# The deep third of a last layer by Strassen's algorithm: seven block products for eight, on a TensorE-bound tower of five layers

## The chip, the cores and the metric

One Trainium2 chip, all 8 cores, each with 256 of the 2048 rows of the input and all of the weights. There is no exchange between cores. The metric is the device time in microseconds of the slowest core; a program is run several times, and the median counts.

## The reference

```python
linear_out = x @ linear_w + linear_b
deep_out = silu(x @ deep1_w + deep1_b)
deep_out = silu(deep_out @ deep2_w + deep2_b)
cross_term = x * (x @ cross_w.T) + cross_b
cross_out = cross_term @ proj_w + proj_b
combined = concatenate([linear_out, deep_out, cross_out], axis=-1)      # 2048 x 3072
combined = (combined - bn_mean) * rsqrt(bn_var + BN_EPS) * bn_gamma + bn_beta
out = silu(combined @ out_w + out_b)                                    # out_w: 3072 x 1024
out = (out - mean(out)) * rsqrt(var(out) + LN_EPS) * ln_gamma + ln_beta # along the row
```

x is 2048 x 1024, all five inner weights are 1024 x 1024, everything is float32.

## The kernel before

**Precision by splitting.** TensorE works on `float32r`, a shortened float32. So each operand is split in two: ScalarE copies it to `float32r` (hi), VectorE subtracts the copy from the original (lo), and a product is made of three matmuls: hi by hi, hi by lo, lo by hi.

**Weights.** They come as a stream of 64 chunks of 128 x 1024 float32 (512 KB), loaded by SyncE's queue into `w_raw`, a ring of 6. `split_hi(c)` (ScalarE, L436) and `split_lo(c)` (VectorE, L540) write chunk c into `w_split`, also a ring of 6. ScalarE's copy waits until TensorE has used chunk c - 6; a load into a slot of `w_raw` waits until VectorE has split what was there.

**Five inner layers.** `LAYERS` are deep1, cross, deep2, proj and linear, 8 tiles each: tile t makes 128 output features for the 256 rows, with weights stationary, in bank t % 8 of PSUM. After it ScalarE and VectorE add the two halves of the result (`tile_low`, `tile_total`), apply Silu or batch norm, and split it for the next layer (`tile_hi`, `tile_lo`). In the same loop over tiles each engine also splits chunk t + 5. The last layer's operands are `deep_norm`, `proj_norm` and `lin_norm` (which lies in `h1_split`, `h_split` in rows of the trace).

**The last layer.** Its contraction has 24 blocks q of 128: 8 deep, 8 proj, 8 linear, one chunk of 128 x 1024 each (chunks 40 to 63). Here activations are stationary (128 x 128, for each of the two groups r of 128 rows) and weights move in 512 columns. `z_step` makes for a chunk 2 row groups x 2 column halves x 3 matmuls = 12, into four banks. These are L383, L385 (hi by hi, hi by lo) and L388 (lo by hi). The first 18 chunks are taken in this way. The last `TAIL` = 6 are taken bank by bank, so that ScalarE's Silu and VectorE's norm of a finished piece run under the matmuls of the next. The fourth bank (`WHOLE`) is stopped ahead of the tail; its quarter is finished in two pieces of 256 columns in other banks, to which `add_base` adds what the fourth bank holds and the bias. TensorE runs a queue written in program order, as do the others; every dependence is a semaphore, and there is no scheduler.

Of the kernel before, what the change touches and what calls it, by code (L numbers as in the profile page):

```python
# [16 lines left out]
P = 128  # L17
ROWS, D = 2048, 1024
R = ROWS // CORES
RT = R // P  # L20
# [8 lines left out]
CHUNKS = TILES + 3 * K  # L29
# [20 lines left out]
Z_PIECES = ((0, 0, 512, 0), (0, 512, 1024, 1), (1, 0, 512, 2), (1, 512, 768, 4), (1, 768, 1024, 5))  # L50


WHOLE = (1, 512, 1024, 3)
# [31 lines left out]

def rec_tower(nc, x_t, stream, params, rows, out):
    ctx = ExitStack()
    with ctx:  # L88
# [12 lines left out]
        lin_norm = h1_split  # L101
        dest = {"deep1": h1_split, "cross": cross_split, "deep2": deep_norm,
# [3 lines left out]
        x_raw = sb("x_raw", [P, K, R])  # L106
        w_raw = sb("w_raw", [P, RAW, D])
# [3 lines left out]
        x_prod = sb("x_prod", [P, RING, R])  # L111
        silu_out = sb("silu_out", [P, RING, R])
        vals = sb("vals", [P, RING, R])
        base = x_prod[:, 0:N // R, :].rearrange("p a r -> p (a r)")
# [28 lines left out]
        w_ready = sem("w_ready")  # L143
        chunk_done = sem("chunk_done")
# [71 lines left out]

        def silu_count(layer, m):
            return ("deep1", "deep2").index(layer) * K + m + 1
# [8 lines left out]
        TOTALLED = ("deep1", "cross", "deep2")  # L227

# [29 lines left out]
        @block.sync  # L258
        def _(sp):
            def load_x(i):  # L260
                lo, hi = X_PIECES[i]
                sp.dma_start(x_raw[:, lo:hi, :], x_t[lo:hi].rearrange("k p r -> p k r")).then_inc(x_loaded[i], 16)

            def lead_source(i):

                c, lo, hi = LEAD[i]
                if c % 2:
                    pair = stream[WIDE + lo // (2 * P):WIDE + hi // (2 * P), :, c // 2 * 2 * P:(c // 2 + 1) * 2 * P]
                    return pair.rearrange("m p n -> p m n")
# [12 lines left out]
            for c in range(K, CHUNKS):  # L282

                sp.wait_ge(w_ready, split_count(c - RAW))
                sp.dma_start(w_raw[:, c % RAW, :], stream[c]).then_inc(w_loaded[c % RAW], 16)
# [8 lines left out]
        def _(pe):  # L294
# [82 lines left out]
            def z_step(q, pieces, first=0, stops=(3 * K - 1,), joins=False):  # L377
# [3 lines left out]
                w_hi_part, w_lo_part = (w_split[:, (TILES + q) % SPLIT, h, :] for h in range(2))  # L381
                for p in pieces:
                    nc.tensor.matmul(z_out(p), hi, w_hi_part[:, p[1]:p[2]], start=q == first, stop=False,  # L383
                                     skip_group_check=joins)
                    nc.tensor.matmul(z_out(p), hi, w_lo_part[:, p[1]:p[2]], start=False, stop=False,  # L385
                                     skip_group_check=joins)
# [5 lines left out]


            wait_bank_read(pe, TILES - BANKS + max(p[3] for p in Z_PIECES))
            for q in range(tail):
                if q % K == 0:

                    pe.wait_ge(act_ready, K * (LAYERS.index(NORMED[q // K]) + 1))
                pe.wait_ge(w_ready, split_count(TILES + q))
                for r in range(RT):  # L400
                    last = z_step(q, main_pieces(r))
                last.then_inc(chunk_done, 1)

            pe.wait_ge(w_ready, split_count(TILES + tail))
            for piece in Z_PIECES[3:]:
                last = z_step(tail, [piece], tail, stops=(tail,))
            last.then_inc(pieces_begun, 1)
            for i, piece in enumerate(Z_PIECES):
                joins = piece not in Z_MAIN
                if joins:  # L410
                    pe.wait_ge(pieces_based, i - 2)
                for q in range(tail + joins, 3 * K):
                    if i == 0:
                        pe.wait_ge(w_ready, split_count(TILES + q))
                    last = z_step(q, [piece], joins=joins)
                last.then_inc(z_done, 1)
# [3 lines left out]
        def _(act):  # L420
# [9 lines left out]
            def split_hi(c):  # L430
# [3 lines left out]
                act.wait_ge(w_loaded[c % RAW], 16 * ((c - K) // RAW + 1))  # L434
                wait_chunk_used(act, c - SPLIT)
                nc.scalar.activation(w_split[:, c % SPLIT, 0, :], w_raw[:, c % RAW, :], ACT.Copy).then_inc(w_hi, 1)  # L436
# [56 lines left out]
            def tile_hi(t):  # L493
                layer, m = layer_of(t)
                wait_value(act, t)
                nc.scalar.activation(dest[layer][:, m, 0, :], vals[:, t % RING, :], ACT.Copy).then_inc(val_hi, 1)

            split_hi(K)
            for t in range(TILES):
# [6 lines left out]
                tile_value(t)  # L506
            tile_hi(TILES - 1)
# [15 lines left out]
        def _(dve):  # L523
# [11 lines left out]
            def split_lo(c):  # L535
                if c >= CHUNKS:
                    return

                dve.wait_ge(w_hi, split_count(c))
                nc.vector.tensor_tensor(w_split[:, c % SPLIT, 1, :], w_raw[:, c % RAW, :],  # L540
                                        w_split[:, c % SPLIT, 0, :].bitcast(F32), ALU.subtract).then_inc(w_ready, 1)
# [32 lines left out]
            def tile_norm(t):  # L574

                layer, m = layer_of(t)
                if layer == "deep2":
# [4 lines left out]
                    dve.wait_ge(act_ready, t - RING + 1)  # L582
                    at = bn_column(layer, m)
                    nc.vector.tensor_scalar(vals[:, t % RING, :], silu_out[:, t % RING, :], scale[:, at:at + 1],
                                            shift[:, at:at + 1], ALU.mult, ALU.add).then_inc(norm_ready, 1)

            def tile_lo(t):
# [3 lines left out]
                nc.vector.tensor_tensor(dest[layer][:, m, 1, :], vals[:, t % RING, :],  # L591
                                        dest[layer][:, m, 0, :].bitcast(F32), ALU.subtract).then_inc(act_ready, 1)

            split_lo(K)
            for t in range(TILES):
# [5 lines left out]
                tile_norm(t)  # L601
            tile_lo(TILES - 1)
            for c in range(TILES + AHEAD, CHUNKS):
                split_lo(c)

            def add_out_bias(i):
                piece = Z_PIECES[i]
                dve.wait_ge(z_done, i + 1)
                nc.vector.tensor_tensor(z_out(piece), z_out(piece), out_bias[:, piece[1]:piece[2]],
                                        ALU.add).then_inc(z_biased, 1)  # L610

            def add_base():

                dve.wait_ge(cross_ready, K)
                wait_chunk_used(dve, TILES + 3 * K - TAIL - 1)
                nc.vector.tensor_tensor(base, z_out(WHOLE), out_bias[:, WHOLE[1]:WHOLE[2]],
                                        ALU.add).then_inc(base_ready, 1)
                dve.wait_ge(base_ready, 1)
                dve.wait_ge(pieces_begun, 1)
                for piece in Z_PIECES[3:]:  # L620
                    _, lo, hi, _ = piece
                    nc.vector.tensor_tensor(z_out(piece), z_out(piece), base[:, lo - WHOLE[1]:hi - WHOLE[1]],
# [37 lines left out]
            dve.wait_ge(ln_loaded, 48)  # L660
# [102 lines left out]
```

## Time and profile before

| | |
|---|---|
| median of 3 runs | 194.73 us (194.38 to 194.84) |
| profiled execution, its own time | 194.18 us |
| its span on the slowest core (first to last instruction) | 192.3 us |
| spans of the eight cores | 190.7 to 192.3 us |
| mean granted TensorE clock of the cores | 0.988 to 0.996 |
| matmuls | 974 |
| moved by DMA | 37.47 MB |

The span is the recorded core's, from first to last instruction; the time holds some 1.9 us more around it. Busy time is what the records of an engine cover. Rows of matmuls overlap, since one starts before the last has ended, so the price of a matmul is read from the distance of starts.

### The profile page before, as it was taken

To read this page: it belongs to the slowest core of one execution; us is meant where nothing else is said; L and a number is where in the kernel's file an instruction comes from. 1 tells how busy PE (TensorE), PEld (TensorE's weight loads), DVE (VectorE), ACT (ScalarE), POOL (GpSimd) and SP (SyncE) were. 2 spreads that over 40 slices of the span, in tenths; PEclk is the share of its full clock that TensorE was granted. 3 is DMA by queue.
4 is the path that set the end of the run, shared out by engine and by line. 5 is a ranking of instruction groups with operands and counts; after the bars stand their busy time and mean duration, and the time that the engine had idled before them with its cause. 6 is when DMAs were issued, how large, how long until landed. Compare 5 with 4: busy or idle time off the path is not lost.

```text
span 192.2 us, 2703 instructions; the slowest of 8 cores (190.7 to 192.3 us)
## 1 busy us (share of the span) xinstructions
PE 184.1 (96%) x974; PEld 159.3 (83%) x974; DVE 129.5 (67%) x202; ACT 111.5 (58%) x192; POOL 13.3 (7%) x24
## 2 busy tenths in 40 slices
PE   7999999999999999999999999999999999999950
PEld 7888888888888888888888888888888888888850
DVE  2276659769999777879987677843554345463684
ACT  5374569879899667689856755744334433421120
POOL 0000239700000000000000000000000000000310
PEclk9999999999999999999999999999999999999995
DMA  4999999898887665566986566588665560000023
GB/s 110 231 297 297 323 285 298 264 364 255 217 229 229 230 211 167 170 213 175 226 302 211 199 207 194 162 268 260 214 193 173 199 205 0 0 0 0 3 109 109
DMA packets 13885, 37.47 MB, mean 195 GB/s; under 512 B 1440, under 2 KB 5024, under 8 KB 13872
## 3 DMA queue, kind: packets, MB, share of 16 engines
q1 hardware_dynamic: 13408, 35.66, 60.4%
q0 software_dynamic: 464, 1.64, 2.5%
q8 instruction: 8, 0.13, 0.3%
q14 instruction: 5, 0.04, 0.1%
HBM read 36.25 MB, written 1.05 MB: 194 GB/s over the span
## 4 chain that ended last, share of the span: by engine, by line
PE 96%; DVE 1%; DVEq 0%; issue 0%; ACT 0%
PE bank L366 31%; PE bank L370 16%; PE bank L383 11%; PE bank L388 11%; PE bank L385 11%; PE bank L297 8%; PE bank L302 4%; PE bank L315 3%; DVE bank L647 0%; DVEq L88 0%; DVE y L656 0%; DVE stats L630 0%; ACT bank L519 0%; DVE mv L635 0%; DVE ones L543 0%
## 5 line engine op out<-in xcount | busy, mean ns | idle before, releaser
L540 DVE TENSOR_TENSOR w_split<-w_raw,w_split 128x1024 fp32r<-128x1024 f32 x56 | 68.5, 1224 | 35.6 <-ACT w_split L436 35.6
L436 ACT ACTIVATE w_split<-w_raw 128x1024 fp32r<-128x1024 f32 x56 | 58.8, 1052 | 29.5 <-PE bank L388 28.1
L366 PE MATMUL bank<-x_split,w_split 128*128 128x512 f32 x128 | 32.1, 393 | 0.1
L366 PEld LDWEIGHTS bank<-x_split,w_split 128*128 128x128 f32 x128 | 23.0, 189 | 4.5 <-ACT w_split L436 0.4
L297 PE MATMUL bank<-x_split,w_split 128*128 128x512 f32 x64 | 19.1, 398 | 0.0
L370 PEld LDWEIGHTS bank<-x_split,w_split 128*128 128x128 f32 x128 | 17.5, 190 | 1.2
L370 PE MATMUL bank<-x_split,w_split 128*128 128x256 f32 x128 | 17.8, 282 | 0.0
L366 PE MATMUL bank<-h_split,w_split 128*128 128x512 f32 x64 | 16.0, 392 | 0.0
L366 PE MATMUL bank<-cross_split,w_split 128*128 128x512 f32 x64 | 16.0, 392 | 0.0
L532 DVE TENSOR_TENSOR w_split<-w_raw,w_split 128x512 fp32r<-128x512 f32 (+1 forms) x17 | 11.0, 661 | 7.3 <-ACT w_split L428 7.2
L428 ACT ACTIVATE w_split<-w_raw 128x512 fp32r<-128x512 f32 (+1 forms) x17 | 10.3, 607 | 7.0 <-DMA w_raw<-stream 6.7
L462 ACT ACTIVATE lows<-bank,shift,scale 128x256 f32<-128x256 f32 x16 | 9.0, 560 | 9.3 <-PE bank L370 9.3
L385 PE MATMUL bank<-w_split,h_split 128*128 128x512 f32 (+1 forms) x38 | 13.5, 356 | 0.0
L383 PE MATMUL bank<-w_split,h_split 128*128 128x512 f32 (+1 forms) x38 | 13.5, 356 | 0.0
L366 PEld LDWEIGHTS bank<-h_split,w_split 128*128 128x128 f32 x64 | 11.5, 189 | 2.0
L366 PEld LDWEIGHTS bank<-cross_split,w_split 128*128 128x128 f32 x64 | 11.5, 189 | 2.1
L388 PE MATMUL bank<-w_split,h_split 128*128 128x512 f32 (+1 forms) x38 | 12.9, 355 | 0.0
L297 PEld LDWEIGHTS bank<-x_split,w_split 128*128 128x128 f32 x64 | 11.2, 189 | 1.9 <-ACT w_split L428 0.2
L385 PE MATMUL bank<-w_split,deep_norm 128*128 128x512 f32 x32 | 12.5, 389 | 0.0
L383 PE MATMUL bank<-w_split,deep_norm 128*128 128x512 f32 x32 | 12.5, 389 | 0.0
L383 PE MATMUL bank<-w_split,proj_norm 128*128 128x512 f32 x32 | 12.4, 389 | 0.0
L385 PE MATMUL bank<-w_split,proj_norm 128*128 128x512 f32 x32 | 12.4, 389 | 0.0
(74 smaller groups left out, 262.8 us busy)
## 6 DMA issues: line engine op xcount, KB each, us to landing
w_raw<-stream SPq DMA_DIRECT2D x56, 512.0 KB, 4.8
w_raw<-stream SPq DMA_DIRECT2D x15, 256.0 KB, 8.6
x_raw<-x_t SPq DMA_DIRECT2D x8, 128.0 KB, 7.2
out<-y SPq DMA_DIRECT2D x3, 256.0 KB, 2.3
out_bias<-rows POOLq DMA_DIRECT2D x1, 512.0 KB, 5.7
ln_gamma<-rows POOLq DMA_DIRECT2D x1, 512.0 KB, 7.4
ln_beta<-rows POOLq DMA_DIRECT2D x1, 512.0 KB, 10.9
w_raw<-stream SPq DMA_DIRECT2D x2, 128.0 KB, 2.4
```

The source lines that it names most:

```text
L297: return nc.tensor.matmul(bank[:, b, :], w, act[:, k, :, :].rearrange("p h r -> p (h r)"), start=k == 0, stop=k == K - 1)
L302: return nc.tensor.matmul(bank[:, b, 0:R], w, act[:, k, 0, :], start=False, stop=False)
L366: nc.tensor.matmul(bank[:, t % BANKS, :], hi[:, k, :], source[layer][:, k, :, :].rearrange("p h r -> p (h r)"), start=k == 0, stop=False)
L370: last = nc.tensor.matmul(bank[:, t % BANKS, 0:R], lo[:, k, :], source[layer][:, k, 0, :], start=False, stop=k == K - 1)
L383: nc.tensor.matmul(z_out(p), hi, w_hi_part[:, p[1]:p[2]], start=q == first, stop=False, skip_group_check=joins)
L385: nc.tensor.matmul(z_out(p), hi, w_lo_part[:, p[1]:p[2]], start=False, stop=False, skip_group_check=joins)
L388: last = nc.tensor.matmul(z_out(p), lo, w_hi_part[:, p[1]:p[2]], start=False, stop=q in stops or p is WHOLE and q == tail - 1, skip_group_ ...
L428: nc.scalar.activation(lead(w_split[:, :, 0, :], i), lead(w_raw, i), ACT.Copy).then_inc(w_hi, 1)
L436: nc.scalar.activation(w_split[:, c % SPLIT, 0, :], w_raw[:, c % RAW, :], ACT.Copy).then_inc(w_hi, 1)
L462: done = nc.scalar.activation(low, part, ACT.Identity, bias=shift[:, at:at + 1], scale=scale[:, at:at + 1])
L532: nc.vector.tensor_tensor(lead(w_split[:, :, 1, :], i), lead(w_raw, i), lead(w_split[:, :, 0, :], i).bitcast(F32), ALU.subtract).then_inc( ...
L540: nc.vector.tensor_tensor(w_split[:, c % SPLIT, 1, :], w_raw[:, c % RAW, :], w_split[:, c % SPLIT, 0, :].bitcast(F32), ALU.subtract).then_ ...
```

## The change

The deep third of the last layer is a product of a 256 x 1024 matrix (two row groups by two groups of four blocks) with a 1024 x 1024 one (two groups of four blocks by two column halves). It is now made by Strassen's algorithm in Winograd's form. For block j (0 to 3) with its partner j + 4, the operands are A11, A12, A21, A22 (row group by block) and B11, B12, B21, B22 (block by column half). In place of eight block products there are seven, each of three matmuls, each into a bank of its own in which the four pairs add up.

- **Chunks.** The last layer has 32 chunks now (40 to 71), of 24 loads. A pair has four: `left` (B11 and B21; 6 matmuls, P1 and P2), `corner` (B22 alone, 512 columns; 3 matmuls, P3), `T1T3` (6, P5 and P7) and `T2T4` (6, P6 and P4). T1T3 and T2T4 are split from sums that VectorE makes in place in `w_raw` (`sum_weights`, four of 512 columns, right behind the corner's split). Two proj chunks of 12 matmuls follow each pair ("two whole chunks behind each pair"), and the 8 linear chunks come last. A pair is loaded by two DMAs with rows of 2 KB (left halves of both blocks, then right halves).
- **Activations.** VectorE writes deep2's values into `x_raw` (`deep_vals`) and keeps them there, makes four sums of four blocks in place (`sum_blocks`, one each at tiles 25 to 28), and both engines split the eight result blocks at tiles 33 and 35 (`split_sums_hi`, `split_sums_lo`) into `sums_split`, which lies in `cross_split`.
- **Bases.** P2, P3 and P4 lie in the banks where the other two thirds go on adding. What P1, P5, P6 and P7 bring to each quarter is added by VectorE into `bases` (`form_bases`, seven adds of 512 columns, in a chain), behind the split of chunk 67. The tail waits for it (`products_done`), since its two short pieces use the banks of P7 and P6. Where the pieces' bias was added, the base with the bias in it is added.

The weights' order in memory, the inner layers' matmuls and the tail's are as before.

```diff
+PRODUCT_BANK = {"P1": 0, "P2": 1, "P3": 2, "P5": 3, "P7": 4, "P6": 5, "P4": 6}
+def z_chunks():
+    raw, others = 0, list(range(K, 3 * K))
+    for j in range(PAIRS):
+        for part, of in (("left", raw), ("corner", raw + 1), ("T1T3", raw + 1), ("T2T4", raw)):
+            yield part, j, of
+        raw += 2
+        for _ in range(2):
+            yield "whole", others.pop(0), raw
+            raw += 1
+    for q in others:
+        yield "whole", q, raw
+        raw += 1
...
+                sp.wait_ge(w_ready, split_count(last_split_of(c - RAW)))
...
+                nc.tensor.matmul(to, hi, w_hi_part, start=j == 0, stop=False)
+                nc.tensor.matmul(to, hi, w_lo_part, start=False, stop=False)
+                return nc.tensor.matmul(to, lo, w_hi_part, start=False, stop=alone and j == PAIRS - 1)
+
+            def products(part, j, c):
+                if part == "left":
+                    product("P1", j, c, deep_norm, j, 0, 0)
+                    return product("P2", j, c, deep_norm, j + K // 2, 0, 1)
+                if part == "corner":
+                    return product("P3", j, c, sums_split, j + K // 2, 0, 1)
+                if part == "T1T3":
+                    product("P5", j, c, sums_split, j + K // 2, 1, 0)
+                    return product("P7", j, c, sums_split, j, 1, 1)
+                product("P6", j, c, sums_split, j, 0, 0)
+                return product("P4", j, c, deep_norm, j + K // 2, 1, 1)
...
+            pe.wait_ge(products_done, 1)
...
+                if part_of(c) == "T1T3":
+                    act.wait_ge(w_summed, 4 * Z_CHUNKS[c - TILES][1] + 2)
+                if part_of(c) == "T2T4":
+                    act.wait_ge(w_summed, 4 * Z_CHUNKS[c - TILES][1] + 4)
                 wait_chunk_used(act, c - SPLIT)
...
+                dve.wait_ge(w_ready, split_count(c))
+                nc.vector.tensor_tensor(b22, b22, b12, ALU.subtract).then_inc(w_summed, 1)
+                nc.vector.tensor_tensor(b12, b12, b11, ALU.subtract).then_inc(w_summed, 1)
+                dve.wait_ge(w_summed, 4 * j + 2)
+                nc.vector.tensor_tensor(b11, b22, b11, ALU.add).then_inc(w_summed, 1)
+                dve.wait_ge(w_summed, 4 * j + 3)
+                nc.vector.tensor_tensor(b21, b21, b11, ALU.subtract).then_inc(w_summed, 1)
...
+                base_step(c11, p1, out_bias[:, 0:N])
+                base_step(c21, p6, c11)
+                base_step(c21, p7, c21)
+                base_step(c12, p1, out_bias[:, N:D])
+                base_step(c12, p6, c12)
+                base_step(c12, p5, c12)
+                nc.vector.tensor_tensor(c22, p7, c12, ALU.add).then_inc(products_done, 1)
```

The order on TensorE at the start of the last layer, before. These rows are one row group of chunk 40, and they stand four times for a pair of blocks:

```order
L383 MATMUL bank<-w_split,deep_norm 128x512
L385 MATMUL bank<-w_split,deep_norm 128x512
L383 MATMUL bank<-w_split,deep_norm 128x512
L385 MATMUL bank<-w_split,deep_norm 128x512
L388 MATMUL bank<-w_split,deep_norm 128x512 x2
```

On TensorE at the same place of the changed kernel, with the semaphores that each row waits for: `left` (P1, P2), `corner` (P3) and the first matmul of `T1T3` (P5). L480 to L482 are the three matmuls of `product`, `cross_split` holds the split sums.

```order
L480 MATMUL bank<-w_split,deep_norm 128x512 [waits w_ready]
L481 MATMUL bank<-w_split,deep_norm 128x512
L482 MATMUL bank<-w_split,deep_norm 128x512
L480 MATMUL bank<-w_split,deep_norm 128x512
L481 MATMUL bank<-w_split,deep_norm 128x512
L482 MATMUL bank<-w_split,deep_norm 128x512
L480 MATMUL bank<-w_split,cross_split 128x512 [waits s_ready,w_ready]
L481 MATMUL bank<-w_split,cross_split 128x512
L482 MATMUL bank<-w_split,cross_split 128x512
L480 MATMUL bank<-w_split,cross_split 128x512 [waits w_ready]
```

A pair goes from four row groups of 6 matmuls to seven products of 3, and TensorE waits for a piece of weights after 6, 3, 6 and 6 matmuls where it waited after 12.

On VectorE at the end of the linear layer and in the last layer, before (the splits of all chunks from 45 on are one row):

```order
L563 SCALAR_TENSOR_TENSOR vals<-bank,scale,lows 128x256
L591 TENSOR_TENSOR h1_split<-vals,h1_split 128x256
L540 TENSOR_TENSOR w_split<-w_raw,w_split 128x1024
L591 TENSOR_TENSOR h1_split<-vals,h1_split 128x256
L540 TENSOR_TENSOR w_split<-w_raw,w_split 128x1024 x19
L616 TENSOR_TENSOR x_prod<-bank,out_bias 128x512
```

On VectorE at the same place of the changed kernel, up to the second pair's last split, with waits: L675 is `split_lo`, L687 to L692 are `sum_weights`.

```order
L737 SCALAR_TENSOR_TENSOR vals<-bank,scale,lows 128x256 [waits act_ready,low_ready]
L766 TENSOR_TENSOR h1_split<-vals,h1_split 128x256 [waits val_hi]
L675 TENSOR_TENSOR w_split<-w_raw,w_split 128x1024 [waits w_hi]
L766 TENSOR_TENSOR h1_split<-vals,h1_split 128x256 [waits val_hi]
L675 TENSOR_TENSOR w_split<-w_raw,w_split 128x1024 [waits w_hi] x2
L675 TENSOR_TENSOR w_split<-w_raw,w_split 128x512 [waits w_hi]
L687 TENSOR_TENSOR w_raw<-w_raw 128x512 [waits w_ready]
L688 TENSOR_TENSOR w_raw<-w_raw 128x512
L690 TENSOR_TENSOR w_raw<-w_raw 128x512 [waits w_summed]
L692 TENSOR_TENSOR w_raw<-w_raw 128x512 [waits w_summed]
L675 TENSOR_TENSOR w_split<-w_raw,w_split 128x1024 [waits w_hi] x5
```

Between two splits stand four sums now, three of them behind a result of VectorE itself. The first pair's corner and sums stand in the iteration of tile 36.

On VectorE at the bases of the changed kernel (`spare` holds them):

```order
L675 TENSOR_TENSOR w_split<-w_raw,w_split 128x1024 [waits w_hi] x8
L771 TENSOR_TENSOR spare<-bank,out_bias 128x512 [waits cross_ready,norm_ready,ln_loaded,chunk_done]
L771 TENSOR_TENSOR spare<-bank,spare 128x512 [waits base_ready] x2
L771 TENSOR_TENSOR spare<-bank,out_bias 128x512 [waits base_ready]
L771 TENSOR_TENSOR spare<-bank,spare 128x512 [waits base_ready] x2
L790 TENSOR_TENSOR spare<-bank,spare 128x512 [waits base_ready]
L675 TENSOR_TENSOR w_split<-w_raw,w_split 128x1024 [waits w_hi] x4
```

The chain of seven stands ahead of the splits of the last four chunks, which nothing stood ahead of before.

## Rows read from the trace of the kernel before

**Rows 1.** The page: busy us, share of the span, instructions.

```profile
PE 184.1 (96%) x974; PEld 159.3 (83%) x974; DVE 129.5 (67%) x202; ACT 111.5 (58%) x192; POOL 13.3 (7%) x24
```

**Rows 2.** The page: the chain that ended last, by engine.

```profile
PE 96%; DVE 1%; DVEq 0%; issue 0%; ACT 0%
```

**Rows 3.** Stretches: busy us of each engine, granted clock, DMA share and GB/s.

```profile
core 4: us, PE busy (x) PEld busy (x) DVE busy (x) ACT busy (x) POOL busy (x), PEclk, DMA share, GB/s
15.00:40.00 25.00, 25.00 (x144) 21.82 (x143) 17.44 (x29) 17.80 (x37) 10.93 (x16) 1.00 0.97 305
119.80:168.80 49.00, 49.00 (x219) 40.56 (x218) 24.75 (x23) 20.99 (x22) 0.00 (x0) 1.00 0.53 164
```

**Rows 4.** TensorE in order of time: start us, us, instruction; last layer and tail.

```profile
119.80 0.40 PE L383 MATMUL bank<-w_split,deep_norm 128*128 128x512 f32 x1
...
168.79 0.28 PE L383 MATMUL bank<-w_split,h_split 128*128 128x256 f32 x1
...
169.50 0.40 PE L383 MATMUL bank<-w_split,h_split 128*128 128x512 f32 x1
169.73 0.40 PE L385 MATMUL bank<-w_split,h_split 128*128 128x512 f32 x1
169.97 0.39 PE L388 MATMUL bank<-w_split,h_split 128*128 128x512 f32 x1
```

**Rows 5.** Waits from 125 to 168.8 us: total us, times, longest; all there are.

```profile
ACT w_split L436 <- PE bank L388: 26.4, 16, 1.7
DVE w_split L540 <- ACT w_split L436: 23.3, 16, 1.5
```

**Rows 6.** VectorE in order of time, at three places.

```profile
48.38 1.22 DVE L540 TENSOR_TENSOR w_split<-w_raw,w_split 128x1024 fp32r<-128x1024 f32 x1
49.52 0.42 DVE L558 TENSOR_TENSOR totals<-bank,lows 128x256 f32<-128x256 f32 x1
49.97 0.42 DVE L571 TENSOR_TENSOR x_prod<-totals,x_raw 128x256 f32<-128x256 f32 x1
50.31 0.42 DVE L591 TENSOR_TENSOR cross_split<-vals,cross_split 128x256 fp32r<-128x256 f32 x1
...
123.34 2.35 DVE L540 TENSOR_TENSOR w_split<-w_raw,w_split 128x1024 fp32r<-128x1024 f32 x2
...
183.09 0.69 DVE L609 TENSOR_TENSOR bank<-bank,out_bias 128x512 f32<-128x512 f32 x1
183.69 0.74 DVE L656 SCALAR_TENSOR_TENSOR y<-y,rstd,ln_beta 128x512 f32<-128x512 f32 x1
```

**Rows 7.** VectorE by line and shape: busy us, mean ns, idle before.

```profile
L540 DVE TENSOR_TENSOR w_split<-w_raw,w_split 128x1024 fp32r<-128x1024 f32 x56 | 68.4, 1223 | 36.1 <-ACT w_split L436 36.0
L532 DVE TENSOR_TENSOR w_split<-w_raw,w_split 128x512 fp32r<-128x512 f32 x15 | 10.3, 692 | 4.7 <-ACT w_split L428 4.3
L616 DVE TENSOR_TENSOR x_prod<-bank,out_bias 128x512 f32<-128x512 f32 x1 | 0.7, 684 | 0.0
```

**Rows 8.** ScalarE: two rows by shape, two in order of time.

```profile
L436 ACT ACTIVATE w_split<-w_raw 128x1024 fp32r<-128x1024 f32 x56 | 58.8, 1052 | 30.0 <-PE bank L388 28.1 <-DMA w_raw<-stream 1.9
L428 ACT ACTIVATE w_split<-w_raw 128x512 fp32r<-128x512 f32 x15 | 9.4, 633 | 4.4 <-DMA w_raw<-stream 4.2
...
120.00 0.56 ACT L462 ACTIVATE lows<-bank,shift,scale 128x256 f32<-128x256 f32 x1 [0.97 <-PE bank L370]
...
122.03 2.00 ACT L436 ACTIVATE w_split<-w_raw 128x1024 fp32r<-128x1024 f32 x2
```

**Rows 9.** VectorE in the last tiles of the linear layer, idle before in brackets.

```profile
120.60 0.48 DVE L563 SCALAR_TENSOR_TENSOR vals<-bank,scale,lows 128x256 f32<-128x256 f32 x1 [0.31 <-ACT lows L462]
121.00 0.41 DVE L591 TENSOR_TENSOR h_split<-vals,h_split 128x256 fp32r<-128x256 f32 x1
121.86 1.23 DVE L540 TENSOR_TENSOR w_split<-w_raw,w_split 128x1024 fp32r<-128x1024 f32 x1 [0.44 <-ACT w_split L436]
```

**Rows 10.** The tile w_raw from 105 to 157 us: its transfers.

```profile
DMA to landing us min/median/max: 4.2/4.4/5.8
```

More of the change, by code:

```diff
@@ L28 @@
 TILES = len(LAYERS) * K
-CHUNKS = TILES + 3 * K
 TAIL = 6
@@ L83, in split_count, with raw_of, part_of, last_split_of @@
     return sum(piece[0] <= c for piece in LEAD) + max(c + 1 - K, 0)
+def raw_of(c):
+    return c if c < TILES else TILES + Z_CHUNKS[c - TILES][2]
+def part_of(c):
+    return "whole" if c < TILES else Z_CHUNKS[c - TILES][0]
+def last_split_of(raw):
+    return raw if raw < TILES else max(c for c in range(TILES, CHUNKS) if raw_of(c) == raw)
+def chunk_columns(c):
+    return slice(D // 2, D) if part_of(c) == "corner" else slice(0, D)
 def rec_tower(nc, x_t, stream, params, rows, out):
@@ L375, in _, with z_step @@
             tail = 3 * K - TAIL
-            def z_step(q, pieces, first=0, stops=(3 * K - 1,), joins=False):
+            def z_step(q, c, pieces, starts=False, stops=(3 * K - 1,), joins=False):
                 act, k, r = dest[NORMED[q // K]], q % K, pieces[0][0]
                 hi, lo = (act[:, k, h, r * P:(r + 1) * P] for h in range(2))
-                w_hi_part, w_lo_part = (w_split[:, (TILES + q) % SPLIT, h, :] for h in range(2))
+                w_hi_part, w_lo_part = (w_split[:, c % SPLIT, h, :] for h in range(2))
                 for p in pieces:
-                    nc.tensor.matmul(z_out(p), hi, w_hi_part[:, p[1]:p[2]], start=q == first, stop=False,
+                    start = starts or p is WHOLE and q == K
+                    nc.tensor.matmul(z_out(p), hi, w_hi_part[:, p[1]:p[2]], start=start, stop=False,
                                      skip_group_check=joins)
@@ L391, in z_step, with product @@
                 return last
[L394 to L401, printed above, removed]
+            def product(name, j, c, act, k, r, half):
+                b = PRODUCT_BANK[name]
+                to = bank[:, b, :]
+                hi, lo = (act[:, k, h, r * P:(r + 1) * P] for h in range(2))
+                w_hi_part, w_lo_part = (w_split[:, c % SPLIT, h, half * N:(half + 1) * N] for h in range(2))
+                alone = name in ("P1", "P5", "P6", "P7")
+                nc.tensor.matmul(to, hi, w_hi_part, start=j == 0, stop=False)
+                nc.tensor.matmul(to, hi, w_lo_part, start=False, stop=False)
+                return nc.tensor.matmul(to, lo, w_hi_part, start=False, stop=alone and j == PAIRS - 1)
@@ new lines, in _ @@
+            wait_bank_read(pe, TILES - BANKS + PRODUCT_BANK["P6"])
+            pe.wait_ge(act_ready, K * (LAYERS.index("deep2") + 1))
+            for c in range(TILES, CHUNKS - TAIL):
+                part, at, _ = Z_CHUNKS[c - TILES]
+                pe.wait_ge(w_ready, split_count(c))
+                if part == "whole":
+                    if at == K:
+                        wait_bank_read(pe, TILES - BANKS + WHOLE[3])
+                    if at % K == 0:
+                        pe.wait_ge(act_ready, K * (LAYERS.index(NORMED[at // K]) + 1))
+                    for r in range(RT):
+                        last = z_step(at, c, main_pieces(r))
+                else:
+                    if part == "corner":
+                        pe.wait_ge(s_ready, 2)
+                    if part == "T2T4" and at == 0:
+                        wait_bank_read(pe, TILES - BANKS + PRODUCT_BANK["P4"])
+                    last = products(part, at, c)
@@ L495, in tile_hi @@
                 wait_value(act, t)
[L496 removed]
+                nc.scalar.activation(dest[layer][:, m, 0, :], value_of(t), ACT.Copy).then_inc(val_hi, 1)
             split_hi(K)
```

131 lines of the change are left out of this document (104 added, 27 removed).

## The prediction, as recorded before the changed kernel ran

> **What bounds the kernel now.** I read the shares of the engines first, then a table of stretches, then the chain that ended last, and only then single instructions. The page gives TensorE 184.1 us of a 192.3 us span, VectorE 67% and ScalarE 58% [rows 1]; the chain is TensorE at 96% [rows 2]. The table of stretches says it for the stage that is changed: from 119.8 to 168.8 us TensorE is busy 49.00 of 49.00 us at a granted clock of 1.00 (2.4 GHz), VectorE 24.75, ScalarE 20.99, the DMA engines 0.53 of the time [rows 3]. The stage is TensorE's alone.
>
> The price of a matmul comes from starts, not from the 0.39 us that a row shows, because matmuls overlap. The last layer's first matmul starts at 119.80, and the tail's first at 168.79. Between them are 18 chunks of 12 matmuls, so one costs 48.99 / 216 = **0.2268 us** [rows 4]. The wait table says who waits for whom: ScalarE waits for TensorE to free a slot of the ring (26.4 us, 16 times), VectorE waits for ScalarE (23.3 us), and TensorE for nobody [rows 5]. A piece of weights is therefore ready long before it is used: after the first few chunks the copy starts as soon as a chunk is freed, five chunks (13.6 us) before its use.
>
> **What is removed.** For the deep third (8 of 24 chunks) the kernel makes 8 x 12 = 96 matmuls of 512 columns. After the change a pair of blocks takes 7 products of 3, so 4 x 21 = 84. Twelve go: 12 x 0.2268 = **2.72 us**. The new order is three matmuls in a row into one bank with three stationary loads; the tail already runs so, and its starts are 0.23 us apart (169.50, 169.73, 169.97) [rows 4]. So the new form costs what the old does. The more frequent waits (32 chunks for 24) cost nothing while they are satisfied: 18 chunk borders lie within the 48.99 us that 216 equal steps fill.
>
> **What is added on VectorE in the stage.** Spacing first. Two splits of 1024 columns take 2.35 us with 1.23 for each, so the second starts 1.12 after the first; behind another split the next instruction starts 1.14 later (48.38 to 49.52). A 512-column add lasts 0.69 and its follower starts after 0.60 (183.09, 183.69). One that waits for its predecessor's result starts 0.11 later than one that does not: 0.45 (49.52 to 49.97) against 0.34 (49.97 to 50.31) [rows 6]. The new sums (512 columns, both inputs in SBUF) are not in the trace. The nearest rows are the lead's 512-column splits at 0.69 [rows 7]; that the operation and the memory matter little is seen at 256 columns, where an add from PSUM, a product in SBUF and a split take 0.42 each [rows 6]. I take 0.60 spacing, with 0.69 as upper bound.
>
> A pair and its two whole chunks then need: five splits of 1024 columns, 5 x 1.14 = 5.70; the corner and four sums, 5 x 0.60 = 3.00; three dependent starts, 0.33; together **9.0 us**. By full durations it is 5 x 1.22 + 5 x 0.69 = 9.6, with the dependent starts 9.9. TensorE needs 45 x 0.2268 = **10.2 us** for the same pair. VectorE fits, with 0.3 to 1.2 us per pair to spare; from half idle it becomes nearly full. The Trainium skill ("VectorE: DVE Perf Modes", section "The DRAIN you can't avoid") says that a following instruction does not start until the one before has drained, whether or not a semaphore stands between. By it the pair would be the 9.6 us of full durations; the trace shows instructions starting 0.09 us before the earlier one's recorded end. Neither passes 10.2 us.
>
> ScalarE: five copies of 1.05 and one of 0.6 (0.63 in the lead) [rows 8], 5.9 of 10.2 us. But now it waits for VectorE too: the T1T3 copy needs the first two sums, T2T4 all four. The copy of T1T3 (1.06) runs while VectorE makes the third and fourth sum (0.71 + 0.71), so it is done as they are. The T2T4 copy runs under the T1T3 subtraction (1.23). What is queued behind ScalarE's wait are the copies of chunks that TensorE reaches later. So the handover is hidden, and VectorE's 9.0 us stand.
>
> **The start of the stage.** Here the ring's lead is smallest, since short chunks use it up. TensorE reaches the first whole chunk (44) at 119.80 + 21 x 0.2268 = 124.56; its split ended before at 121.86 + 1.23 = 123.09 [rows 9]. VectorE may come later by 1.47 us. Extra work ahead of it: the eight-block split of the sums, 1.14, at tile 35; four sums less the half-width of the corner at tile 36, 4 x 0.60 + 0.33 - 0.54 = 2.19. Together 3.33 us. Each tile of the linear layer has VectorE idle 0.44 + 0.31 = 0.75 us and ScalarE 0.97 [rows 8, 9]; four tiles (36 to 39) absorb 3.0. So chunk 44 is late by 0.3 and keeps **1.1 us** of slack. The other additions fall where more tiles follow: four sums of activation blocks (0.60 each, one per tile, against 0.75 idle) and one more 1.14 split at tile 33, with ScalarE's 1.05 beside it. Nothing of this reaches TensorE, since a tile's weights are split five tiles ahead. If that cover were gone it would cost at most these 3.3 us once.
>
> **The bases.** Seven adds of 512 columns from PSUM, each waiting for the one before: 7 x (0.68 + 0.03) = 5.0 us (the one row of this kind is 0.68 [rows 7]). TensorE ends the last product at 119.80 + 156 x 0.2268 = 155.2. VectorE's split of the chunk that takes its slot ends at 155.2 + 1.06 + 1.23 + 0.1 = 157.6, the bases at 162.6. TensorE asks for them ahead of the tail, after 204 matmuls, at 166.1. Spare: 3.5 us. The four last splits follow from 162.6; the second of them is wanted after 168.1. The last one hangs on the freeing of its slot as before, and the final adds only read another tile. The tail, from TensorE's 168.79 to the end, moves forward as it is.
>
> **Transfers.** The same 24 loads of 512 KB, eight of them in rows of 2 KB instead of 4 KB, and four per 10.2 us: 205 GB/s. At its densest (15 to 40 us) this core got 305 GB/s at 0.97 busy, with lead pieces of 1 and 2 KB rows among them [rows 3]. At that rate one takes 1.72 us, and landing takes 4.2 to 5.8 us in the stage [rows 10]. A pair's two buffers are held until its T2T4 split, and the loads behind them in the queue come in a bunch: for the second pair that is about 12 us into the stage (chunk 44's split ends at 3.6, then 0.34, two splits 2.3, corner and sums 3.3, two splits 2.3). The chunk that they feed is copied when chunk 50 is done, at 78 x 0.2268 = 17.7 us. Hidden; if that cover were gone, a load would cost 1.7 us each.
>
> **Sum.** Profiled execution 194.18 us (span 192.3 and 1.9 around it). 194.18 - 2.72 + 0 = 191.46. The median of the runs is 0.55 above the profiled execution, so in its terms 194.73 - 2.72 = **192.0 us**.
>
> **The rivals.**
> *VectorE becomes the bound in part (7 in 100).* For it: 9.0 to 9.9 of 10.2 us, and no row has four sums in place on buffers that DMA also fills. At 20% over my spacing the pair takes 10.8; three pairs follow the first, 3 x 0.6 = 1.8, less 1.1 of slack, is 0.7 lost: 192.7. Against it: all the durations are rows of the same instruction.
> *One wait somewhere (5 in 100):* chunk 44's split, or the bases, late by about 1 us: 193.0. Against it 1.1 and 3.5 us of slack.
> *The handover is serial (8 in 100); this one ends slower.* If the copies of T1T3 and T2T4 are not hidden, ScalarE's 1.06 comes twice onto VectorE's 9.0: 11.3 with two semaphore steps, 3 x 1.1 - 1.1 = 2.2 lost of 2.72, 194.2, no change. If a third copy (the whole chunk behind them, which ScalarE cannot begin while it stands at a sum) is exposed too, 12.3: 3 x 2.1 - 1.1 = 5.2 lost, 194.73 + 2.5 = 197.2. It decides at a pair of 10.2 + (2.72 + 1.1) / 3 = 11.5 us. For it: each hand-over is now ACT to DVE to ACT to DVE in one queue each. Against it: when work is waiting, the trace shows two splits back to back with no idle (123.34) while ScalarE's two copies run ahead (122.03) [rows 6, 8].
> *That the matmuls don't go away* is excluded by the order of instructions.
>
> **How the numbers follow.** About 0.3% (0.6 us) is what a measurement of this kernel can tell from no change. The forecast has 80 in 100, 191.5 to 192.4. The partial cases reach 193.0. Outside are the serial hand-over and a little of the rest, so the range is 191.4 to 193.3. Faster: 0.80 + 0.07 + 0.05 = 0.92; the serial case splits into 0.03 same and 0.05 slower.
>
> **What the new profile would show.** TensorE with no idle from 119.8 until 2.7 us before the old end; 204 matmuls in 46.3 us ahead of the tail, the tail's first at about 166.1; VectorE's busy time in the stage up from 24.75 to about 43 us (for each of three pairs 9.6 in place of four splits, 4.9; 5.0 for the bases), in an unchanged 1.22 and 0.69 each; the linear layer's VectorE idle gone from tile 35 on. Wrong would be: a TensorE wait released by the subtraction of chunk 44 or of a T1T3 or T2T4 chunk; a start distance above 0.23 us in the products; a wait of the tail for the bases.

## The result and the profile after

| | before | after |
|---|---|---|
| median | 194.78 us (194.38 to 196.79, 4 runs) | 191.59 us (191.41 to 192.16, 4 runs) |
| ratio | 1 | 0.9837, 95% interval 0.9808 to 0.9867 |
| spans of the cores | 190.7 to 192.3 us | 188.5 to 189.8 us |
| matmuls | 974 | 962 |

The kernel is faster by 1.6%. Measured again with five rounds, it took 191.92 us against 194.62, ratio 0.9867 (0.9848 to 0.9886), so 2.7 us. Forecast were 192.0 us and a gain of 2.72.

The page after, busy us and shares, answers to [rows 1]:

```profile
PE 181.3 (96%) x962; PEld 157.0 (83%) x962; DVE 154.6 (81%) x239; ACT 119.0 (63%) x202; POOL 13.5 (7%) x24
```

TensorE's busy time fell by 2.8 us and VectorE's rose by 25. The stretches (columns as in [rows 3]), cut at the forecast start of the tail:

```profile
119.80:166.10 46.30, 46.30 (x208) 38.43 (x207) 43.42 (x50) 27.20 (x30) 0.00 (x0) 1.00 0.70 205
166.10:182.80 16.70, 16.70 (x91) 14.50 (x91) 11.46 (x20) 3.12 (x5) 1.78 (x2) 1.00 0.05 17
```

TensorE is still without idle, at a granted clock of 1.00. VectorE went from 24.75 us busy of 49.0 to 43.42 of 46.3. TensorE in order of time, the first matmul of the last layer, the tail's first, and the first two wide ones of the tail; these answer to [rows 4]:

```profile
120.12 0.40 PE L480 MATMUL bank<-w_split,deep_norm 128*128 128x512 f32 x1
...
166.39 0.28 PE L463 MATMUL bank<-w_split,h_split 128*128 128x256 f32 x1
...
167.10 0.40 PE L463 MATMUL bank<-w_split,h_split 128*128 128x512 f32 x1
167.34 0.40 PE L465 MATMUL bank<-w_split,h_split 128*128 128x512 f32 x1
```

From 120.12 to 166.39 are 46.27 us, 204 x 0.2268 to the last digit; before it was 48.99. The stage has given 2.72 us, and the tail has only moved. What changed is who waits for whom, from 119 to 166 us, against the two rows of [rows 5]:

```profile
ACT w_split L560 <- DVE w_raw L688: 6.1, 2, 3.3
ACT w_split L560 <- DMA w_raw<-stream: 4.3, 4, 2.3
ACT w_split L560 <- issue: 3.2, 1, 3.2
ACT w_split L560 <- PE bank L468: 2.1, 2, 1.1
DVE w_split L675 <- ACT w_split L560: 2.0, 3, 1.1
...
ACT w_split L560 <- PE bank L482: 0.6, 2, 0.3
```

ScalarE's copies waited 26.4 us for TensorE before, and now 2.7 (2.1 and 0.6); they wait for VectorE's sums and for loads. VectorE's waits fell from 23.3 to 2.0 us. The stage's second engine works nearly without a pause, and there is no row of TensorE. VectorE in order of time over the second and the third pair (start us, us):

```profile
126.65 0.69 DVE L687 TENSOR_TENSOR w_raw<-w_raw 128x512 f32<-128x512 f32 x1
127.26 0.69 DVE L688 TENSOR_TENSOR w_raw<-w_raw 128x512 f32<-128x512 f32 x1
127.98 0.69 DVE L690 TENSOR_TENSOR w_raw<-w_raw 128x512 f32<-128x512 f32 x1
128.70 0.69 DVE L692 TENSOR_TENSOR w_raw<-w_raw 128x512 f32<-128x512 f32 x1
129.31 6.50 DVE L675 TENSOR_TENSOR w_split<-w_raw,w_split 128x1024 fp32r<-128x1024 f32 x6
135.84 0.69 DVE L687 TENSOR_TENSOR w_raw<-w_raw 128x512 f32<-128x512 f32 x1
```

The row with x6 holds five wide splits and the corner. A sum lasts 0.69 and the next starts after 0.61, or 0.72 where it needs a result. From pair to pair are 9.19 us; the working said 9.0, and the upper bound 9.9. The difference lies in the splits: the sums take 2.66 us (2.73 reckoned), the six splits 6.53 (6.30 reckoned). Then the bases and ScalarE ahead of them, same run:

```profile
155.84 1.06 ACT L560 ACTIVATE w_split<-w_raw 128x1024 fp32r<-128x1024 f32 x1 [1.46 <-DMA w_raw<-stream]
157.13 1.06 ACT L560 ACTIVATE w_split<-w_raw 128x1024 fp32r<-128x1024 f32 x1 [0.23 <-DMA w_raw<-stream]
```

```profile
156.94 2.51 DVE L675 TENSOR_TENSOR w_split<-w_raw,w_split 128x1024 fp32r<-128x1024 f32 x2 [1.11 <-ACT w_split L560]
159.37 0.68 DVE L771 TENSOR_TENSOR spare<-bank,out_bias 128x512 f32<-128x512 f32 x1
...
163.71 0.69 DVE L790 TENSOR_TENSOR spare<-bank,spare 128x512 f32<-128x512 f32 x1
```

The seven adds take 5.03 us (forecast 5.0), but they begin at 159.4 and not at 157.6, behind two splits whose loads landed late. The transfers of `w_raw` from 119 to 160 us, on the core shown:

```profile
DMA to landing us min/median/max: 4.4/7.0/9.0
```

The median landing is 7.0 us (by core 5.9 to 7.6), where before it was 3.9 to 4.8 by core. That is the one thing in the trace that the prediction did not have.

### The profile page after: what moved, and what is told of

The parts are those of the page before. It is cut to its first block, busy times and chain, and to the rows that moved or that the text cites. A ratio compares the mean times of both kernels' runs of the same rounds, so it can differ in the third digit from the quotient of the medians.

```text
span 189.8 us, 2744 instructions; the slowest of 8 cores (188.5 to 189.8 us)
## 1 busy us (share of the span) xinstructions
PE 181.3 (96%) x962; PEld 157.0 (83%) x962; DVE 154.6 (81%) x239; ACT 119.0 (63%) x202; POOL 13.5 (7%) x24
## 4 chain that ended last, share of the span: by engine, by line
PE 91%; DMA 3%; DVE 1%; SPq 1%; ACT 1%; DVEq 0%; issue 0%
PE bank L445 31%; PE bank L449 16%; PE bank L468 8%; PE bank L465 8%; PE bank L463 8%; PE bank L376 7%; PE bank L381 4%; PE bank L481 3%; PE bank L482 3%; PE bank L480 3%; DMA w_raw<-stream 3%; DVE bank L852 0%; DVEq L142 0%; SPq L351 0%; SPq L332 0%
## 5 line engine op out<-in xcount | busy, mean ns | idle before, releaser
L675 DVE TENSOR_TENSOR w_split<-w_raw,w_split 128x1024 fp32r<-128x1024 f32 x64 | 74.9, 1188 | 10.5 <-ACT w_split L560 10.1
L560 ACT ACTIVATE w_split<-w_raw 128x1024 fp32r<-128x1024 f32 x64 | 64.6, 1024 | 21.6 <-DMA w_raw<-stream 6.3
L449 PE MATMUL bank<-x_split,w_split 128*128 128x256 f32 x128 | 17.9, 283 | 0.0
L547 ACT ACTIVATE w_split<-w_raw 128x512 fp32r<-128x512 f32 (+1 forms) x17 | 10.2, 607 | 8.2 <-DMA w_raw<-stream 7.7
L381 PE MATMUL bank<-x_split,w_split 128*128 128x256 f32 x64 | 12.1, 281 | 0.0
L732 DVE TENSOR_TENSOR totals<-bank,lows 128x256 f32<-128x256 f32 x24 | 10.1, 419 | 2.1 <-ACT lows L589 2.1
```

Source lines behind the costliest of these rows:

```text
L381: return nc.tensor.matmul(bank[:, b, 0:R], w, act[:, k, 0, :], start=False, stop=False)
L449: last = nc.tensor.matmul(bank[:, t % BANKS, 0:R], lo[:, k, :], source[layer][:, k, 0, :], start=False, stop=k == K - 1)
L547: nc.scalar.activation(lead(w_split[:, :, 0, :], i), lead(w_raw, i), ACT.Copy).then_inc(w_hi, 1)
L560: nc.scalar.activation(w_split[:, c % SPLIT, 0, at], w_raw[:, raw % RAW, at], ACT.Copy).then_inc(w_hi, 1)
L675: nc.vector.tensor_tensor(w_split[:, c % SPLIT, 1, at], w_raw[:, raw % RAW, at], w_split[:, c % SPLIT, 0, at].bitcast(F32), ALU.subtract). ...
L732: nc.vector.tensor_tensor(total, part, low, ALU.add).then_inc(total_ready, 1)
```

## The experiments

Ratios are to the kernel before, with 95% intervals. The stage is the time from the last layer's first matmul to the tail's first on the core named.

**The twelve matmuls put back.**

```diff
-                    return product("P3", j, c, sums_split, j + K // 2, 0, 1)
+                    product("P3", j, c, sums_split, j + K // 2, 0, 1)
+                    return product("P3", j, c, sums_split, j + K // 2, 0, 1, again=True)
```

> The changed kernel with its twelve matmuls put back: P3 is made twice for each pair, so that the corner chunk has 6 matmuls of 512 columns in place of 3 (the output's P3 part is counted twice). All of the changed kernel's other work stays: sums, extra splits, bases, loads in two halves. Theory (only the count of matmuls sets the time, everything added is hidden): 12 x 0.2268 = 2.72 us come back, so as long as the kernel before, ratio 1.000 within 0.3%. Rival (something else in the change also gives or takes time, say the order of banks or the more frequent waits): off from 1.000 by that amount; the measured gain of 3.2 us against 2.72 would have 0.5 us of it left, ratio 0.9975.

Measured 194.53 us, ratio 0.9989 (0.9968 to 1.0011). The stage of the slowest core:

```profile
120.08 0.40 PE L480 MATMUL bank<-w_split,deep_norm 128*128 128x512 f32 x1
...
169.07 0.28 PE L463 MATMUL bank<-w_split,h_split 128*128 128x256 f32 x1
```

48.99 us, exactly the kernel before. In this stage all of the change but the count of matmuls costs nothing on TensorE. The rival's 0.9975 (another 0.5 us) lies inside the interval of the times, near its edge; the stage has no room for it.

**Without the sums of weights.** The four lines of `sum_weights` and ScalarE's two waits for them are taken out:

```diff
-                nc.vector.tensor_tensor(b22, b22, b12, ALU.subtract).then_inc(w_summed, 1)
-                nc.vector.tensor_tensor(b12, b12, b11, ALU.subtract).then_inc(w_summed, 1)
...
-                if part_of(c) == "T1T3":
-                    act.wait_ge(w_summed, 4 * Z_CHUNKS[c - TILES][1] + 2)
```

> The changed kernel without the four sums of weights per pair and ScalarE's waits for them (T1T3 and T2T4 are split from the raw blocks, so the output is another). VectorE's pair falls from 9.0 to about 6.3 us. Theory (the sums are wholly hidden): the time of the changed kernel, 191.6 us, ratio to the kernel before 0.984 to 0.986. Rival (VectorE or the hand-over costs part of the gain): faster than the changed kernel by that part, 0.3 us or more.

Measured 192.27 us (191.59 to 192.33), ratio 0.9852 (0.9803 to 0.9901): not faster than the changed kernel. VectorE's busy time in the same stretch is 36.39 us in place of 43.42:

```profile
119.80:166.10 46.30, 46.30 (x210) 38.48 (x209) 36.39 (x38) 27.90 (x31) 0.00 (x0) 1.00 0.65 205
```

The stage takes 46.26 to 46.27 us on every core, as with the sums. The sums and their hand-over are wholly hidden.

**Four and two more adds per pair.** How far is VectorE from its limit? Behind `sum_weights`, with 4 and then with 2:

```diff
+                for i in range(4):
+                    nc.vector.tensor_tensor(y[:, i // 2, i % 2 * N:(i % 2 + 1) * N], b22, b12, ALU.add)
```

> Four more 512-column adds on VectorE behind the four sums of each pair (they write a tile that is overwritten later). VectorE's pair is 9.0 + 4 x 0.60 = 11.4 us against TensorE's 10.2. Theory of the budget: three pairs lose 1.2 us each beyond what slack is left; the first four adds fall in the linear layer and use up the slack of chunk 44 (1.5 us) and 0.9 more. So 5.3 us lost: about 196.9 us, ratio 1.011 to 1.016, slower than before. Rival (VectorE has far more room than its sum of spacings says, for instance since a lead of several chunks carries it over): under 1 us lost, ratio under 0.99.

> Two more 512-column adds on VectorE behind the sums of each pair, half of the experiment with four. VectorE's pair is 9.0 + 1.2 = 10.2 us, just TensorE's. Theory: at the edge, 0 to 0.5 us lost against the changed kernel, ratio 0.985 to 0.989. Rival (each add costs its 0.69 us, or the pair's true need is above 9.0): 4 x 1.4 less 1.5 of slack, 4 us lost, ratio above 1.0.

Both came out slower than the budget: 201.87 us, ratio 1.0312 (1.0249 to 1.0374), and 196.05 us, ratio 1.0052 (1.0026 to 1.0078). The second is also what its rival (4 us lost) would give, so the time alone does not decide between them. But the cores differ: spans of 194.8 to 198.3 us with four adds, of 189.3 to 193.9 with two.

With four, the stage took 51.41 us on core 0 and as long on cores 3, 5 and 6, 5.14 over 46.27, and 53.33 on core 1. The expectation had 5.3, but the terms that it names (0.9, and three times 1.2) add up to 4.5. On core 0 TensorE lost 0.7 us up to the first whole chunk, 2.0 at T1T3 of the second pair, and 1.2 at each of the last two, as budgeted. The tail took some 1.2 us longer there as well (24.7 us in place of 23.5), for which the budget has no term and this text no cause.

With two, the stage took 46.79 us on core 3, 0.52 over (budget 0 to 0.5), about as long on core 7, 47.05 and 47.30 on cores 1 and 5, and 48.81 on core 0. So the budget of VectorE comes near on four cores with four adds and on two with two. On most of the others a second wait stands ahead of the tail. TensorE's waits on core 0 with two adds:

```profile
PE bank L463 <- DVE spare L792: 1.9, 1, 1.9
PE bank L376 <- ACT w_split L547: 1.4, 1, 1.4
```

The first row is the wait for the last base (the second is from the kernel's start). VectorE there, ahead of the bases:

```profile
151.78 6.89 DVE L675 TENSOR_TENSOR w_split<-w_raw,w_split 128x1024 fp32r<-128x1024 f32 x6
159.97 1.23 DVE L675 TENSOR_TENSOR w_split<-w_raw,w_split 128x1024 fp32r<-128x1024 f32 x1 [1.29 <-ACT w_split L560]
162.58 1.22 DVE L675 TENSOR_TENSOR w_split<-w_raw,w_split 128x1024 fp32r<-128x1024 f32 x1 [1.39 <-ACT w_split L560]
163.72 0.68 DVE L773 TENSOR_TENSOR spare<-bank,out_bias 128x512 f32<-128x512 f32 x1
```

VectorE stood idle for 2.7 us at two splits for which ScalarE had no data yet, and the bases stood behind them in its queue. A wait of two microseconds can cost more than itself: on core 2 (2.18 us of waiting) the following starts are 0.43 us apart, not 0.23, for a while, and so on core 0 (1.86); on cores 4 and 6 (1.76 and 2.26) they stay at 0.23. Core 2:

```profile
168.79 0.58 PE L463 MATMUL bank<-w_split,h_split 128*128 128x256 f32 x1 [2.18 <-DVE spare L792]
...
170.23 0.63 PE L463 MATMUL bank<-w_split,h_split 128*128 128x512 f32 x1
170.66 0.63 PE L465 MATMUL bank<-w_split,h_split 128*128 128x512 f32 x1
...
172.28 0.39 PE L468 MATMUL bank<-w_split,h_split 128*128 128x512 f32 x1
```

**The bases behind all splits.**

```diff
             for c in range(TILES + AHEAD, CHUNKS):
                 split_lo(c)
-                if c == last_product + SPLIT:
-                    wait_chunk_used(dve, last_product)
-                    dve.wait_ge(ln_loaded, 48)
-                    form_bases()
+            wait_chunk_used(dve, last_product)
+            dve.wait_ge(ln_loaded, 48)
+            form_bases()
```

> The seven adds of the bases stand behind the last of the weight splits, not behind that of chunk 67. The last split waits until TensorE has used chunk 65, 166.4 us in the trace of the changed kernel, and ends 2.4 us later; the seven adds take 5.0 us. Theory: TensorE stands 7.4 us ahead of the tail, the time rises by about 7.4 us to 199.0, ratio 1.02, more if the granted clock falls after the pause. Rival (the bases' place does not matter, TensorE has other work): no change against the changed kernel.

Measured 201.95 us, ratio 1.0365 (1.0319 to 1.0410), 10.0 us over the changed kernel. TensorE on the slowest core:

```profile
173.92 0.58 PE L463 MATMUL bank<-w_split,h_split 128*128 128x256 f32 x1 [7.42 <-DVE spare L790]
...
175.36 0.63 PE L463 MATMUL bank<-w_split,h_split 128*128 128x512 f32 x1
175.79 0.63 PE L465 MATMUL bank<-w_split,h_split 128*128 128x512 f32 x1
```

and the stretches around the pause (columns as in [rows 3]):

```profile
173.90:179.60 5.70, 5.68 (x16) 4.75 (x17) 1.45 (x3) 0.00 (x0) 0.00 (x0) 0.50 0.00 0
179.60:185.00 5.40, 5.40 (x25) 4.42 (x24) 1.45 (x3) 0.60 (x1) 0.00 (x0) 0.98 0.00 0
```

The wait is 7.42 us, as worked out. The other 2.5 us are the clock: after the pause it is granted at 0.50 (1.2 GHz) for 5.7 us. Six narrow matmuls there take 1.44 us (175.36 - 173.92) where they take 0.71 at full clock (169.50 - 168.79 in [rows 4]), and nine wide ones 3.84 (to 179.20) in place of 2.04. This is what the place of the bases is worth, and what a miss would cost.

**The changed kernel again.** No edit.

> The changed kernel again, five rounds. Theory (twelve matmuls, nothing else): 2.72 of 194.7 us, ratio 0.986. Rival (the 3.2 us of the first measurement are real, another 0.5 us comes from elsewhere): ratio 0.9837 or lower.

191.92 us (191.66 to 192.43), ratio 0.9867 (0.9848 to 0.9886). The theory's 0.986 lies in the interval, the rival's 0.9837 does not. The slack of the bases is thinner here, on the slowest core. VectorE's last base and TensorE's first tail matmul on core 0:

```profile
165.25 0.69 DVE L790 TENSOR_TENSOR spare<-bank,spare 128x512 f32<-128x512 f32 x1
```

```profile
166.45 0.28 PE L463 MATMUL bank<-w_split,h_split 128*128 128x256 f32 x1
```

0.5 us. On cores 1, 3, 4 and 6, whose loads landed at a median of 6.1 to 6.2 us, it is 3.3 us; on 0, 2, 5 and 7, at 7.2 to 7.5 us, it is 0.5 to 1.7.

**Fewer whole chunks behind a pair.** The same work in another order, one and none in place of two:

```diff
-        for _ in range(2):
+        for _ in range(1):
             yield "whole", others.pop(0), raw
```

> One whole proj chunk behind each pair in place of two; the other four follow the last pair. The work of each engine is the same, only the order differs. TensorE needs 33 x 0.2268 = 7.5 us for a pair and its chunk, VectorE 9.0 - 1.14 = 7.9. Theory (the whole chunks are VectorE's cover): about 0.4 us per pair is lost once the lead is used up, 1.0 us in all with T1T3's hand-over: 192.6 us, ratio 0.990 to 0.992. Rival (order does not matter, since VectorE's total fits): ratio as the changed kernel's, 0.984 to 0.986.

> No whole chunk behind a pair: the four pairs follow each other, then all proj chunks. Same work in all. TensorE needs 21 x 0.2268 = 4.8 us for a pair, VectorE 9.0 - 2.3 = 6.7 and the exposed copy of T1T3. Theory: 5.7 us are lost of TensorE's time, so 3.0 us slower than before: 197.7, ratio 1.013 to 1.018. Rival (order does not matter): ratio 0.985.

Measured 192.69 us, ratio 0.9899 (0.9884 to 0.9914), and 197.78 us, ratio 1.0162 (1.0138 to 1.0186). The stage of the slowest core took 47.37 and 52.08 us, so 1.10 and 5.81 over 46.27; expected were 1.0 and 5.7 (the ratio of the first, 0.9899, is just below the range that was expected). TensorE's waits with none:

```profile
PE bank L480 <- DVE w_split L675: 4.9, 3, 1.9
```

L480 is the first matmul of a product, here that of T1T3: three waits, one for each pair behind the first, for VectorE's subtraction. VectorE itself has no idle between the pairs; its first sums start 6.91 us apart (124.24, 131.15, 138.06), where TensorE needs 4.8. So it is VectorE's work and not a hand-over that costs. That was the rival "VectorE becomes the bound" of the prediction; with two whole chunks behind a pair it does not come, with none it turns the gain into a loss.

**Where the late loads come from.** The kernel with two more adds, once with the bases behind the split of chunk 65, and once with a pair loaded in whole rows; and the changed kernel with the bases behind chunk 65.

```diff
-                if c == last_product + SPLIT:
+                if c == last_product + 4:
```

```diff
-                    pair = stream[TILES + at:TILES + at + K // 2 + 1:K // 2, :, columns].rearrange("m p n -> p m n")
-                    sp.dma_start(w_raw[:, c % RAW, :].rearrange("p (m n) -> p m n", m=2), pair).then_inc(
-                        w_loaded[c % RAW], 16)
+                    block = at if part == "left" else at + K // 2
+                    sp.dma_start(w_raw[:, c % RAW, :], stream[TILES + block]).then_inc(w_loaded[c % RAW], 16)
```

> The kernel with two more adds per pair, but with the bases behind the split of chunk 65 in place of 67. In the trace of two more adds four cores have TensorE standing 1.8 to 2.3 us ahead of the tail for the last base; VectorE there waited 1.3 and 1.4 us for ScalarE's copies of chunks 66 and 67, which waited for loads that had come in a bunch. Theory (late loads, not VectorE's work, made that wait): the wait goes, and only what the pair's VectorE time costs is left, 0 to 0.7 us against the changed kernel: 191.9 to 192.6, ratio 0.986 to 0.990. Rival (VectorE's total work is the cause): the splits behind the bases come late instead, and the time stays at 194.6 to 196, ratio about 1.00.

> The kernel with two more adds per pair, with a pair's two loads taken as whole rows of 4 KB (each buffer gets one block and not the left or right halves of two; the output is another, the work is the same). Theory (the loads land late because they are asked for in a bunch): landing stays at 6 to 7.5 us and the time at 194.6 to 196. Rival (rows of 2 KB are what is slow): landing back near 4.5 us, TensorE's wait for the bases gone, 192.5 us.

> The changed kernel with the bases behind the split of chunk 65. In its traces the last base ends 0.5 to 3.3 us ahead of the tail by core. Theory (that slack is enough there): the same time, ratio 0.985 to 0.988, with the slack at 3 us or more on all cores. Rival (in some executions a late load makes the slowest core wait): faster than the changed kernel's 0.9867 by 0.2% or more.

With the bases earlier, two more adds cost 0.8 us against the changed kernel's 191.92 and 1.1 against the 191.63 below, measured beside it: 192.69 us, ratio 0.9892 (0.9857 to 0.9926). The stage took 46.80 us on the slowest core, and TensorE waited for no base. So most of the 4 us was the place of the bases, behind two splits that hang on loads. The added work only took the slack away: with two more adds the last base ends 0.2 to 0.3 us ahead of the tail on cores 3 and 7, where the loads are early. With whole rows nothing is better: 196.34 us, ratio 1.0055 (1.0022 to 1.0088). Core 0 there, its transfers, and TensorE's wait:

```profile
DMA to landing us min/median/max: 4.7/7.4/10.0
```

```profile
PE bank L461 <- DVE spare L790: 1.8, 1, 1.8
```

With rows of 2 KB core 0 had a median of 7.3 us. The size of the rows is not the cause. What changed is when the loads are asked for. SyncE's issues (start us, us from the first to the end of the last), in the kernel before (core 4), the changed kernel (core 2) and the kernel without the sums (core 1):

```profile
111.94 43.47 SPq L285 DMA_DIRECT2D w_raw<-stream  x18
```

```profile
141.02 15.16 SPq L357 DMA_DIRECT2D w_raw<-stream  x10
```

```profile
138.48 18.46 SPq L357 DMA_DIRECT2D w_raw<-stream  x10
```

In the changed kernel a pair's two buffers are freed late. Four loads are asked for from 121.2 us, four from 131.8, and then ten in 15.2 us, where the kernel before asks for eighteen in 43.5. Without the sums the ten come sooner and wider apart, the median landing is 4.8 to 6.3 us by core, and the last base ends 3.3 us ahead of the tail on every core. This speaks for the bunch as the cause, but VectorE's work is another there too, so it is argued and not shown by itself. Nor does it say why the cores fall into two halves, since SyncE asks at the same distances on both; that stays open.

The changed kernel with earlier bases took 191.63 us, ratio 0.9833 (0.9804 to 0.9861). By the number this is what the rival expected (0.3% below 0.9867), and below the 0.985 of the theory. But the changed kernel's own first measurement was 0.9837, the intervals overlap, and the stage is 46.27 us on every core in both, so no gain is shown. Its slack is 5.6 us on every core (core 0: the last base at 158.88, the tail at 165.19). It is the sturdier of the two, not a faster one that could be shown.

## Why the prediction was right, and where it missed

- **The count of matmuls: right.** 2.72 us were forecast; the stage gave 48.99 - 46.27 = 2.72, putting the matmuls back took them again, and the changed kernel's second measurement gave 2.7. The first measurement's 3.2 us contains the forecast in its interval (2.6 to 3.7 us).
- **Price of the new form: right.** Three matmuls in a row into one bank with a wait in front of every three or six run at 0.2268 us.
- **VectorE's pair of 9.0 us: right to 0.2.** It is 9.19. At 10.2 us the predicted limit appeared (0.5 us lost with two more adds), and at 11.4 the stage lost 5.1 us, on cores with no other wait; that 5.3 had been expected is in part luck, as its terms give 4.5. A sum of full durations is 9.6; the spacing of the rows was nearer. The rule of the Trainium skill ("VectorE: DVE Perf Modes", section "The DRAIN you can't avoid"), read as the prediction read it, would have it at that 9.6; the trace does not agree, as a sum starts 0.08 us before the recorded end of the one ahead of it (126.65 + 0.69 against 127.26). The same section of the Trainium skill adds that a next op that is not held starts earlier, which the prediction left out and these starts agree with. It also says that the semaphore costs nothing extra; here a sum that waits for the one ahead starts 0.72 us after it, and one that does not 0.61.
- **The start of the stage: near.** Chunk 44's split ended at 122.18 + 1.23 = 123.41, and TensorE used it from 120.12 + 4.76 = 124.88: 1.5 us of slack, forecast 1.1.
- **The hand-over hidden: right.** Taking the sums and ScalarE's waits away made nothing faster.
- **The bases: the duration right, the slack wrong.** The step "VectorE's split of the chunk that takes its slot ends at 157.6 ... Spare: 3.5 us" took it that the copy of chunk 67 waits only for its slot. It waits for its load. The spare on the slowest core is 2.0 us in the first profile and 0.5 in the second; on the four cores with the earlier loads it is 3.3 in the second, near the forecast. This rests on the step on transfers: "Landing takes 4.2 to 5.8 us" was read from a kernel that asks for one load every 2.72 us, and I held the bunch that I had described myself against the first user behind it, not against the last. In the changed kernel it costs nothing. Two adds more per pair, and it costs about 3 us (ratio 1.0052, and 0.9892 with the bases earlier).
- **The rivals.** VectorE as the bound and the serial hand-over did not come; the one wait ahead of the tail is near, for a reason that its line did not name.

## What to carry to other kernels

Where one engine is busy through a stage, the gain of removing its work is the count times the distance of starts, as long as the second engine's period, summed from the distances of its own starts, stays under the first's; the order in which light and heavy pieces alternate decides that as much as the total. A one-off piece of work that the bound engine waits for should not stand behind work that hangs on a transfer. And slack is to be recomputed with the transfers of the changed kernel: when buffers are held longer, loads come in bunches, and here they landed later (a median of 7.0 us for 4.5), though the bytes are the same.

## What was not expected of the hardware

- A pause of TensorE of 2.18 us ahead of the tail was followed by the low clock (0.60 granted on average from 168.8 to 173.0 us, starts 0.43 us apart, the level of 1.2 GHz), one of 2.26 us on another core was not, nor was one of 2.30 us with four more adds, and one of 7.42 us was followed by 5.7 us at 0.50. The prediction had counted waits at their own length.
- With the same program and the same bytes, the median landing of a 512 KB load in the stage split the cores in two halves, 6.1 to 6.2 and 7.2 to 7.5 us, one core of 0 and 1, of 2 and 3, of 4 and 5, and of 6 and 7 in each. Before the change the medians were 3.9 to 4.8 us.
- Sums made in place on buffers that transfers also fill, and on blocks of 4 x 128 columns, last 0.69 us like any other add of 512 columns.
